# Routed rows weighted in VectorE and added into one DRAM row per token

## What was changed

Each routed row is multiplied by its weight when VectorE takes it out of PSUM, and the indirect DMA adds it to the DRAM row of its token (`compute_op=ALU.add`). That row begins as residual plus shared expert (tiles 0 to 5) or as the residual alone (tiles 6 to 8). An addition waits until the one before it has landed. In a mixed tile both halves may hold the same token, so it is added in two transfers, one per half, with the rows of the other half sent to spare rows: 26 additions in all. The weights of a tile's rows are found by 18 matmuls with the same one-hot matrices that find its tokens; for that the weights are split into three bfloat16 pieces. The diagonals, the sums that began ahead in PSUM, and VectorE's combination are gone; five transfers read back one row per token, and TensorE adds what was loaded only for tiles 6 to 8, whose shared expert is computed at the end.

```diff
-    MIXED = (0, 1, 4)
-    SUMMED = [t for t in range(NT) if t not in MIXED]
     BATCHES = [(0, 3), (3, 6), (6, NT - 1), (NT - 1, NT)]
+    LOADS = [(0, 1), (1, 3), (3, 5), (5, 7), (7, NT)]
...
-    y_dram = nc.dram_tensor("y_rows", (TOP * TOK + R * P, D), F32).ap()
+    y_dram = nc.dram_tensor("y_rows", (TOK + P, D), F32).ap()
...
+        def loaded_with(t):
+            return next(i for i, (a, b) in enumerate(LOADS) if a <= t < b)
+
+        def additions(r):
+            return r + sum(n < r for n in MIX_POS)
...
+            sp.dma_start(y_dram[SF * P:TOK, :].rearrange("(t p) d -> p t d", p=P),
+                         resid[:, SF:NT, :]).then_inc(rows_begun, 16)
+            sp.dma_start(y_dram[TOK:TOK + P, :], resid[:, 0, :]).then_inc(rows_begun, 16)
...
+            for t in range(SF):
+                sp.wait_ge(y_ready, t + 1)
+                sp.dma_start(y_dram[t * P:(t + 1) * P, :], acc[:, t, :]).then_inc(rows_begun, 16)
...
-            sp.wait_ge(y_stored[0], 16 * ((R + 1) // 2))
-            sp.wait_ge(y_stored[1], 16 * (R // 2))
-            for t in range(NT):
-                sp.dma_start(yg[:, t, :, :], y_dram[TOP * t * P:TOP * (t + 1) * P, :].rearrange(
-                    "(p k) d -> p k d", k=TOP)).then_inc(yg_loaded[t], 16)
+            sp.wait_ge(y_added, 16 * additions(R))
+            for i, (a, b) in enumerate(LOADS):
+                sp.dma_start(acc[:, a:b, :], y_dram[a * P:b * P, :].rearrange(
+                    "(t p) d -> p t d", p=P)).then_inc(rows_loaded[i], 16)
...
-            def scatter(r):
+            def add_rows(r, half=0):
                 pool.wait_ge(y_ready, SF + r + 1)
+                pool.wait_ge(y_added, 16 * (additions(r) + half))
+                at = SLOT[r] + half * MIXES
                 nc.gpsimd.indirect_dma_start(
-                    out=y_dram, out_offset=bass.IndirectOffsetOnAxis(ap=dest[:, SLOT[r]:SLOT[r] + 1], axis=0),
-                    in_=yb[:, r % 2, :], in_offset=None,
-                ).then_inc(y_stored[r % 2], 16)
+                    out=y_dram, out_offset=bass.IndirectOffsetOnAxis(ap=dest[:, at:at + 1], axis=0),
+                    in_=yb[:, r % 2, :], in_offset=None, compute_op=ALU.add,
+                ).then_inc(y_added, 16)
...
-            LAG = 5
+            LAG = 4
             for r in range(R + LAG):
                 if r < R:
                     gather(r)
                 if r == LAG:
                     pool.wait_ge(dest_ready, 1)
+                    pool.wait_ge(rows_begun, 16 * (SF + 2))
+                if r - LAG - 1 in MIX_POS:
+                    add_rows(r - LAG - 1, 1)
                 if r >= LAG:
-                    scatter(r - LAG)
+                    add_rows(r - LAG)
             for i, (a, b) in enumerate(BATCHES):
                 pool.wait_ge(mv2_ready, b)
                 nc.gpsimd.tensor_tensor(var_eps2[:, a:b], mv2[:, a:b, 1], eps[:, :].broadcast_to([P, b - a]),
...
-            def diagonals(j):
-                act.wait_ge(rw_ready, 1)
-                for k in range(TOP):
-                    nc.scalar.activation(diag[:, j, k, :], ident[:, :], ACT.Copy,
-                                         scale=rw[:, k, SUMMED[j]:SUMMED[j] + 1]).then_inc(diag_ready, 1)
-
...
+            def split_weights():
+                rest = rw[:, :, :].rearrange("p k t -> p (k t)")
+                for j in range(3):
+                    link(v.tensor_copy(rw_pieces[:, j, :], rest))
+                    if j < 2:
+                        link(v.tensor_tensor(rw_rest[:, :], rest, rw_pieces[:, j, :], ALU.subtract))
+                    rest = rw_rest[:, :]
+                for j in range(3):
+                    last = v.tensor_tensor(id_weights[:, :, j * R:(j + 1) * R], in_tile,
+                                           rw_pieces[:, j, :].unsqueeze(2).broadcast_to([P, TOP * NT, R]), ALU.mult)
+                last.then_inc(id_weights_ready, 1)
+
+            def find_weights():
+                dve.wait_ge(slot_weights_done, 1)
+                link(v.tensor_copy(slot_pieces[:, :, :], ps_hi[:, 2, P:P + 3 * R].rearrange("p (j r) -> p j r", j=3)))
+                link(v.tensor_tensor(slot_weight[:, :], slot_pieces[:, 0, :], slot_pieces[:, 1, :], ALU.add))
+                link(v.tensor_tensor(slot_weight[:, :], slot_weight[:, :], slot_pieces[:, 2, :], ALU.add))
 
             def keep_rest_of_x(r, u):
...
             def keep_y(r, u):
                 dve.wait_ge(mm2_done, SF + r + 1)
-                if not isinstance(r, int) or r >= 2:
-
-                    dve.wait_ge(y_stored[u], r // 2 * 16 if isinstance(r, int) else (r - u) * 8)
-                v.tensor_copy(yb[:, u, :], routed_y_bank(r)).then_inc(y_ready, 1)
+                if r >= 2:
+
+                    dve.wait_ge(y_added, 16 * additions(r - 1))
...
             def find_tokens():
                 dve.wait_ge(index_done, 1)
                 link(v.tensor_copy(found[:, :], ps_hi[:, 2, 0:3 * R]))
-                link(v.tensor_scalar(token_t[:, :], found[:, R:2 * R], 15, 7, ALU.bitwise_and,
-                                     ALU.logical_shift_left))
-                dve.wait_ge(spare_ready, 1)
-                v.tensor_tensor(idx[:, :], token_t[:, :], found[:, 0:R], ALU.add).then_inc(idx_ready, 1)
+                v.scalar_tensor_tensor(out=idx[:, :], in0=found[:, R:2 * R], scalar=float(P), in1=found[:, 0:R],
+                                       op0=ALU.mult, op1=ALU.add).then_inc(idx_ready, 1)
 
 
             def find_rows():
-                link(v.tensor_scalar(choice[:, :], found[:, R:2 * R], 4, None, ALU.arith_shift_right))
                 dve.wait_ge(idx_ready, 1)
-                link(v.scalar_tensor_tensor(out=dest_f[:, :], in0=idx[:, :], scalar=float(TOP), in1=choice[:, :],
-                                            op0=ALU.mult, op1=ALU.add))
-                link(v.tensor_tensor(dest_f[:, :], dest_f[:, :], spare[:, :], ALU.subtract))
-                link(v.tensor_tensor(dest_f[:, :], dest_f[:, :], found[:, 2 * R:3 * R], ALU.mult))
-                link(v.tensor_tensor(dest_f[:, :], dest_f[:, :], spare[:, :], ALU.add))
-                v.tensor_copy(dest[:, :], dest_f[:, :]).then_inc(dest_ready, 1)
+                link(v.scalar_tensor_tensor(out=dest_f[:, :], in0=idx[:, :], scalar=spare[:, :],
+                                            in1=found[:, 2 * R:3 * R], op0=ALU.subtract, op1=ALU.mult))
+                v.tensor_scalar(dest[:, 0:PURE], dest_f[:, 0:PURE], spare[:, :], None, ALU.add)
+                for i in range(2):
+                    at = PURE + i * MIXES
+                    last = v.tensor_scalar(dest[:, at:at + MIXES], dest_f[:, PURE:R], in_half[:, i:i + 1],
+                                           spare[:, :], ALU.mult, ALU.add)
+                last.then_inc(dest_ready, 1)
...
-            def combine(t):
-                dve.wait_ge(yg_loaded[t], 16)
-                dve.wait_ge(y_ready, t + 1)
-                dve.wait_ge(rw_ready, 1)
-                for k, done in enumerate((mix0_ready, mix_ready)):
-                    v.scalar_tensor_tensor(out=acc[:, t, :], in0=yg[:, t, k, :], scalar=rw[:, k, t:t + 1],
-                                           in1=acc[:, t, :], op0=ALU.mult, op1=ALU.add).then_inc(done, 1)
-                    dve.wait_ge(done, MIXED.index(t) + 1)
-
             def moments2(t):
-                if t in SUMMED:
-                    dve.wait_ge(sum_done, SUMMED.index(t) + 1)
+                dve.wait_ge(*((rows_loaded[loaded_with(t)], 16) if t < SF else (sum_done, t - SF + 1)))
                 v.bn_stats(stats2[:, t, :], sum_of(t)).then_inc(stats2_ready, 1)
...
+            def slot_weights():
+                pe.wait_ge(id_weights_ready, 1)
+                for i in range(TOP * NT):
+                    last = mm(ps_hi[:, 2, P:P + 3 * R], at_pos[:, i, :], id_weights[:, i, :], start=(i == 0),
+                              stop=(i == TOP * NT - 1))
+                last.then_inc(slot_weights_done, 1)
...
-            def begin_sum(t):
-                if t < SF:
-                    pe.wait_ge(y_ready, t + 1)
-                mm(sum_of(t), ident[:, :], acc[:, t, :] if t < SF else resid[:, t, :], start=True, stop=False)
-
             def end_sum(t):
-                pe.wait_ge(yg_loaded[t], 16)
-                for k in range(TOP):
-                    last = mm(sum_of(t), diag[:, SUMMED.index(t), k, :], yg[:, t, k, :], start=False, stop=(k == TOP - 1))
-                last.then_inc(sum_done, 1)
+                pe.wait_ge(rows_loaded[loaded_with(t)], 16)
+                mm(sum_of(t), ident[:, :], acc[:, t, :], start=False, stop=True).then_inc(sum_done, 1)
 
             down(R - 2, (R - 2) % 2)
             hid_transpose(R - 1, (R - 1) % 2)
-            pe.wait_ge(diag_ready, TOP * len(SUMMED))
             pe.wait_ge(gated_ready, R)
-            for t in SUMMED[:3]:
-                begin_sum(t)
             down(R - 1, (R - 1) % 2)
             shared_up(UNITS - 1)
```

(69 more changed lines are left out.)

## The program it belongs to

```python
scores = softmax(xf @ gate_w.T)              # 1152 tokens, 8 experts
_, idx = top_k(scores + gate_b, 2)           # two experts per token
w = take_along_axis(scores, idx)             # their weights
h = silu((x @ w1 + b1) * (x @ w3 + b3))      # per expert, width 352
oe = h @ w2 + b2
y = sum over the two experts of w * oe
z = shared expert of x, same form
out = layernorm(h1 + y + z)
```

## Baseline

| | before |
|---|---|
| median of three runs | 215.43 us |
| the profiled execution's own time | 215.0 us |
| its span | 213.3 us |
| mean granted TensorE clock (share of 2.4 GHz) | 0.994 |
| TensorE busy | 199.1 us (93%) |
| VectorE busy | 124.0 us (58%) |
| ScalarE busy | 102.3 us (48%) |
| GpSimd busy | 86.7 us (41%) |
| DMA bytes | 33.70 MB |
| indirect transfers, gather and scatter | 22 and 22, about 0.98 us of GpSimd each |

### One profiled run, no edit

The page is one execution under the profiler, slowest core; times in us unless marked ns, Lnnn a source line. Parts: engine busy times, 40 slices in busy tenths (PEclk is TensorE's granted clock), DMA queues, the critical chain, the costliest instruction groups (busy, mean ns, idle before and its releaser), DMA issues.

```text
span 213.3 us, 5421 instructions
## 1 busy us (share of the span) xinstructions
PE 199.1 (93%) x1819; PEld 151.4 (71%) x1819; DVE 124.0 (58%) x369; ACT 102.3 (48%) x229; POOL 86.7 (41%) x126
## 2 busy tenths in 40 slices
PE   7998997998999999899899999999999999999970
PEld 7998965776776556677588687687686687886750
DVE  1899434455445979953746555564574476441672
ACT  5866698775573172223648344443444354322032
POOL 7800099559563000043135453444355442331062
PEclk9999999999999999999999999999999999999997
DMA  6999826454456892011912363363273412011945
GB/s 210 349 369 370 291 68 196 144 151 137 138 151 214 231 354 91 0 52 32 286 54 77 106 222 126 92 236 117 88 258 77 133 56 54 25 51 57 319 165 175
DMA packets 24597, 33.70 MB, mean 158 GB/s; under 512 B 2198, under 2 KB 21243, under 8 KB 24571
## 3 DMA queue, kind: packets, MB, share of 16 engines
q1 hardware_dynamic: 22460, 27.60, 39.8%
q0 software_dynamic: 2112, 5.77, 8.4%
HBM read 26.67 MB, written 5.24 MB: 150 GB/s over the span
## 4 chain that ended last, share of the span: by engine, by line
PE 63%; DVE 12%; issue 10%; POOL 9%; DMA 3%; ACT 1%; SPq 0%; DVEq 0%; POOLq 0%
PE ps_hi L1358 11%; PE ps_lo L1322 11%; PE ps_lo L1309 5%; PE ps_hi L1341 3%; POOL w_lo L561 3%; PE ps_lo L1387 3%; PE ps_lo L1332 3%; PE ps_lo L1328 3%; PE ps_lo L1326 3%; PE ps_hi L1258 3%; PE ps_hi L1406 3%; PE ps_hi L1360 3%; PE ps_lo L1233 3%; PE ps_hi L1296 2%; PE ps_hi L1243 2%
## 5 line engine op out<-in xcount | busy, mean ns | idle before, releaser
L581 POOL DMA_INDIRECT xg<-h_rows,idx x22 | 21.5, 976 | 55.2 <-PE ps_hi L1296 30.6
L994 DVE TENSOR_TENSOR work<-ps_lo,scratch 128x352 f32<-128x352 f32 (+1 forms) x44 | 21.1, 518 | 27.9 <-PE ps_lo L1332 27.3
L589 POOL DMA_INDIRECT y_rows<-yb,dest x22 | 21.7, 986 | 26.9 <-DVE yb L1011 26.9
L1358 PE MATMUL ps_hi<-w2s,hidT 128*128 (+1 forms) x108 | 26.2, 379 | 0.0
L1322 PE MATMUL ps_lo<-w3s,xT 128*128 x72 | 24.8, 467 | 1.0 <-issue 1.0
L1387 PE MATMUL ps_lo<-h1T,sw 128*128 128x384 f32 (+1 forms) x72 | 25.5, 493 | 0.3 <-DVE work L1022 0.3
L642 ACT ACTIVATE scratch<-ps_lo 36x576 f32<-36x576 f32 x32 | 20.6, 644 | 9.8 <-PE ps_lo L1233 9.3
L747 ACT ACTIVATE xT<-ps_hi 128x256 f32<-128x256 f32 x22 | 8.4, 383 | 33.3 <-PE ps_hi L1296 33.3
L1358 PEld LDWEIGHTS ps_hi<-w2s,hidT 128*128 128x128 f32 (+1 forms) x108 | 19.3, 190 | 2.0
L755 ACT ACTIVATE work<-work 128x352 f32<-128x352 f32 x22 | 10.9, 497 | 15.8 <-DVE work L1004 15.8
L1387 PEld LDWEIGHTS ps_lo<-h1T,sw 128*128 128x128 f32 (+1 forms) x72 | 12.4, 181 | 8.4 <-issue 3.0
(11 more groups left out here) (207 smaller groups left out, 450.0 us busy)
## 6 DMA issues: line engine op xcount, KB each, us to landing
w1s<-in_w SPq DMA_DIRECT2D x8, 352.0 KB, 8.3
w3s<-in_w SPq DMA_DIRECT2D x8, 352.0 KB
scratch<-in_b SPq DMA_DIRECT2D x2, 1408.0 KB, 9.2
resid<-in_w SPq DMA_DIRECT2D x8, 352.0 KB, 3.5
yg<-y_rows SPq DMA_DIRECT2D x9, 256.0 KB, 4.7
w2s<-in_w SPq DMA_DIRECT2D x8, 256.0 KB
wp<-in_wp_T SPq DMA_DIRECT2D x4, 432.0 KB, 6.6
wp<-in_wp_T SPq DMA_DIRECT2D x6, 272.0 KB, 4.3
```

The lines of the kernel that those rows point to most:

```text
L581: nc.gpsimd.indirect_dma_start(out=xg[:, r % 2, :], out_offset=None, in_=h1_dram, in_offset=bass.IndirectOffsetOnAxis(ap=idx[:, SLOT[r]:SL ...
L589: nc.gpsimd.indirect_dma_start(out=y_dram, out_offset=bass.IndirectOffsetOnAxis(ap=dest[:, SLOT[r]:SLOT[r] + 1], axis=0), in_=yb[:, r % 2, ...
L994: v.tensor_tensor(dst[rows, :], ps_lo[rows, u * 2 + i, 0:HID], b13[rows, bass.ds(e * H2 + i * HID, HID)], ALU.add).then_inc(done, 1)
L1358: last = mm(routed_y_bank(r), hidT[0:m, u, j, :], own, start=start, stop=stop)
```

## Measured

The kernel now needs 23.0% more time.

The changed kernel takes 265.11 us (median of four runs, 263.25 to 266.40) against 215.47 us before in the same series: a ratio of 1.2305, 95% interval 1.2266 to 1.2344, or 49.6 us more. The prediction was 218.5 us with a range of 213 to 227.

What follows compares the result with a forecast made beforehand. TensorE paced the loop before; serial additions would barely keep up, then form a chain behind the last mixed tile. 215.4 + 5.8 (additions) - 3.1 (cheaper end) + 0.4 (front less opening sums) = 218.5 us, range 213 to 227.

Steps and rivals of the forecast that it cites:

- the whole loss of 5.8 us behind the last mixed tile: After the last mixed tile (ready at 181.34): six serial additions end at 201.7 us; the last scatter landed at 195.9 before.
- the period of 3.4 us: Routed loop: time per serial addition, from landing, GpSimd restart and reading the old row; five take 17.0 us against 16.8.
- a landing of 2.8 us: Routed loop: each addition lands like the earlier scatters, 2.8 us after issue at the median.
- 0.4 us for adding: Each addition's transfer: reading the old DRAM row adds an estimated 0.4 us.
- a restart of about 0.2 us: Between additions: GpSimd restarts after each landing; included in the 3.4 us period without a size of its own.
- a period of 4 us, towards 228 us, as its worst case: Routed loop: with 4 us per addition the loop itself would be slowed, taking the kernel towards 228 us.
- the 1 us forecast in front: In front of the loop: the new weight matmuls give back about 1 us.
- its gains behind the loop: After the last landing: 9.5 us instead of 12.6, gaining 3.1 us; perhaps 0.6 us more from opening sums.
- Its other case, a period of 2.6 us: Strongest opposing case: adding costs no more than plain transfer, additions end at 196.9, kernel 213.5 us; faster overall had 0.27.
- Two of its terms: Tail: first 128 KB load lands in about 2.7 us; nine tiles of statistics at about 0.64 us make 5.8 us.
- Another 0.6 us, for the opening sums: Tail: opening sums leave TensorE's work there, saving perhaps 0.6 us.

## Review

### Why the prediction had the direction right and the size wrong

**The cause.** The 49.6 us come from the rule that each of the 26 additions waits until the previous one has landed, and from what an adding transfer takes to land. With that wait gone, by giving each addition its own DRAM tensor, and with the gathers issued one place earlier, the kernel took 216.25 us; with the same early gathers and the wait in place it took 264.93 us (one run). The wait is worth 48.7 us. The separate tensors did not make the transfers shorter: they landed in 3.8 us at the median, in the changed kernel in 3.9. Additions to one tensor without the wait were not tried. With the wait kept and every adding transfer made a plain one, the kernel took 228.22 us, 13.2 us over the kernel before in its series: a plain chain would have cost about a quarter of the loss, and adding makes up the rest.

**Seen rightly: the chain against TensorE's pace.** The prediction set the period of the serial additions against the loop's 16.8 us per four steps (five additions, since a mixed tile takes two) and forecast slower. This is the mechanism. It placed the kernel just at the edge, where the loop barely holds, and put the whole loss of 5.8 us behind the last mixed tile. The kernel is far beyond that edge: additions start every 5.29 us on average ((245.98 - 113.73) / 25), four steps took 27.8 us, and the loss grew along the whole loop.

**The step that failed: the period of 3.4 us.** It was the sum of a landing of 2.8 us, 0.4 us for adding, and a restart of about 0.2 us. The trace has 5.3 us in its place: 4.4 us of landing on average and 0.9 us of pause. All three terms were too small, adding and the pause by far.

- Adding. A plain scatter landed in 2.4 us in a quiet stretch, an adding one in 3.7 to 3.8. On average over the chain a plain transfer took 2.9 us and an adding one 4.4 us (3.0 and 4.5 us with early gathers), so adding cost 1.5 us and not 0.4. No row of the kernel before bore on the 0.4. GpSimd's own instruction is 0.6 us longer (1574 ns for an adding transfer, 982 ns for a plain one), and the landing is counted from its start, so up to 0.6 us of the difference can be that. The packets of GpSimd's queue changed too. Before, 44 transfers made 2112, 48 each. After, 22 gathers at 48 leave 3744 of 4800 for 26 additions, 144 each; with plain transfers in their place the queue had 2304, again 48 each. That the packets explain the time is an inference. Measured as a whole, adding instead of overwriting cost 36.7 us with early gathers (264.9 against 228.2) and 29.8 us with late ones (265.1 against 235.3).
- The pause. From a landing to the start of GpSimd's next transfer at least 0.7 us pass. With overlapping transfers it was never on the path; in a chain it is paid 25 times, 17.5 us. The pauses measured add up to 23 us, since some additions also waited for a result that was late. The prediction allowed about 0.2 us each, 5 us in all.
- Other transfers. A landing beside the weight transfers for mixed tiles took up to 7.2 us, where the longest before the change took 4.4 and was not on the path. With those transfers left out from the second mixed tile on, no landing took over 4.3 us and the kernel took 251.67 us (one run), 13.4 us less. The prediction had no term for this.

Put together, a quiet period is 3.8 + 0.7 = 4.5 us, and five of them 22.5 us, before any collision. The prediction had a period of 4 us, towards 228 us, as its worst case, and by its own terms that was too low: 26 such periods from the first addition, at about 111.7 us (110.74 and the 1 us forecast in front), end at 215.7 instead of 195.9, which with its gains behind the loop makes about 231 us, an estimate. The range ended at 227, so the unmeasured cost of adding was given too little room. (Its other case, a period of 2.6 us, was put at 213.5 us and adds up to 213.7.)

**Not seen: the gathers' place.** The change issues each gather one place later in GpSimd's order, behind an addition that may still be waiting. While the additions wait for one another this is hidden (264.93 us with early gathers, 265.11 with late ones). Without the waiting it cost 16.7 us (232.9 against 216.25), and with plain serial transfers 7.1 us (235.3 against 228.2). The prediction did not price it. In the measured outcome it shows no cost, but a repair that only took the waiting away would have won 32 us instead of 49.

**The front: about 1 us was forecast, 2.0 us at the first routed tile and 2.8 us at the first yb were measured.** The 18 matmuls that find the weights take 0.74 us, near the forecast. The rest is VectorE: splitting and spreading the weights stands ahead of the shared expert's sums, and TensorE's next transpose waits for those. VectorE's timeline of the kernel after, and the transpose it delays:

```profile
96.64 1.54 DVE L986 TENSOR_TENSOR id_weights<-scratch,rw_pieces 128x396 bf16<-128x396 bf16 x3
98.09 0.75 DVE L1050 TENSOR_TENSOR acc<-ps_hi,resid 128x256 f32<-128x256 f32 x2
98.61 0.41 PE L1307 MATMUL ps_hi<-ident,xg 128*128 128x128 f32 x2 [1.62 <-issue]
```

The same sum started at 95.54 us before and the transpose at 96.64, so the first routed tile is 2.0 us later. That the transpose waits for the sum is read from the kernel's order; the profile names no releaser there.

**The tail: right in its sum, partly by luck.** From the landing of the last transfer to the last normalisation the forecast was 9.5 us instead of 12.6; 9.7 us passed (249.72 to 259.46), a gain of 2.9 us where 3.1 were forecast. Two of its terms missed in opposite directions: the first statistics came after 2.1 us and not 2.7, and eight tiles of statistics took 6.6 us where nine had been put at 5.8, since VectorE waited for loads and for TensorE's sums. Another 0.6 us, for the opening sums that leave TensorE's order, can't be told from the runs. To the end of the span pass 14.8 us after and 17.4 before. The shorter tail is real, but the granted clock in it is 0.53 on average, against 0.92 before, and 0.50 during the last sums. TensorE stood idle for 7 us ahead of them, and each of their matmuls shows 634 ns:

```profile
L1539 PE MATMUL ps_hi<-acc,ident x6: 634/634/796, 255.6 to 257.9; 128*128 128x256 f32 x6
```

Before the change matmuls of this shape took 379 ns in the tail. Four of the new ones take 2.09 us of the chain, where four had taken 1.08 us: half the rate. So about 1 us of the tail's gain, as an estimate from these rows, went to the lower of the two clock levels, 1.2 instead of 2.4 GHz.

**Why nothing is left even without the waiting.** The run without the wait and with early gathers, at 216.25 us, closes the account: the first yb 2.4 us later (111.9 against 109.5), the same 83 us of loop, a last transfer that lands 1.3 us later after its start (3.7 us for adding, 2.4 for the plain one), and a tail 2.6 us shorter. 2.4 + 1.3 - 2.6 is 1.1 us, and 1.2 us were measured.

The Trainium skill, in "DMA: Bandwidth & Descriptors", section "Anatomy of one DMA — SWDGE (gpsimd) path", puts most of a small transfer's 2 us into waiting for the confirmation from memory and gives about 2.0 us plus the bytes over 436 GB/s; as an estimate from that, 128 KB take 2.3 us. The trace agrees for plain scatters in quiet stretches, 2.4 us. An adding transfer took 3.7 us here, so the fit does not hold for it, and the measurement decides.

The same page of the Trainium skill, section "Rules for kernel authors", says that an accumulating DMA must wait for the semaphore of an earlier one that touches the same bytes, since the sum may otherwise be lost. No run here shows such a loss. It is why the wait cannot simply be dropped while two tiles may hold one token.

### What to carry to other kernels

In this kernel a transfer that overlapped cost what its issue cost; the same transfer in a chain cost its landing, plus the pause to the next issue, plus every collision with other traffic. When a change makes transfers wait for one another, multiply the whole period by their number, count the halves that need a second transfer, and compare it with the pace of the loop; take the landing beside the loop's other loads, and not only the quiet one. If one term of that period has no row yet, as adding in DRAM had none, its uncertainty is multiplied as well: 1 us of period was 25 us of kernel here.

### What the runs showed of the hardware that was not expected

- An indirect adding transfer of 128 rows of 1 KB holds GpSimd for 1574 ns against 982 ns for a plain one, makes 144 packets against 48, and lands after 3.6 us at the least against 2.4.
- After a landing GpSimd starts its next indirect transfer only 0.7 us later.
- Additions that ran beside copies within SBUF took 6.9 to 7.2 us to land, those beside loads from DRAM 4.5 to 5.3 us, quiet ones 3.6 to 3.9 us.
- With 26 overlapping additions, landings of up to 6.6 us and DMA engines 58% busy, the loop kept TensorE's pace to 0.1 us in 83.
- Late gathers are invisible beside a slower chain and cost 16.7 us without it: two faults in one change don't add.
